# Edge and threshold tests as bytes in four planes of a word, turned by one fp32 transpose, with masks by shift and AND

## The chip, the cores and the metric

The kernel runs on one core of a Trainium2 chip. The metric is device time in microseconds (us), from the start to the end of one execution. The text calls TensorE PE, VectorE DVE, ScalarE ACT, GpSimd POOL and SyncE SP. A weight load of PE is its loading of the stationary operand of a matmul.

## The reference

A graph attention layer over 4096 nodes with 128 features, and behind it a layer of eight small expert networks.

```python
x = x + gnn(layernorm(x), h0, a, temp, adj)
x = x + ffn(layernorm(x)[None], ...)[0]

def gnn(x, h0, a, temp, adj):
    e = leaky_relu(x @ a[:F] + (x @ a[F:]).T, 0.2)       # 4096 x 4096 of rank 1 + 1
    U = softmax(where(adj > 0, e, -9e15), axis=1)
    prop_u = U @ x                                       # first propagation
    rowsum = sum(U * 0.5 * U, axis=1)
    feat = soft_threshold(mix(x, prop_u, rowsum, temp), 1e-6)
    pu = U @ feat                                        # second propagation
    return mix(feat, pu, h0, rowsum, temp)
def ffn(x, ...):      # 8 experts, top 2 by the router, gelu, 128 -> 256 -> 128
```

The leaky relu has only two slopes, so an entry of exp(e) is one of two products: a factor of the row times a factor of the column, the positive pair where the sum of the two logits is above zero, the negative pair elsewhere. U @ x is therefore two matrix products whose left sides are masks: edge and positive, edge and negative. The kernel never forms U.

## The kernel before

The 4096 rows are eight superblocks of 512 rows (four row tiles). The 4096 columns are 32 column tiles of 128; four of them make a chunk, the unit in which `adj` is loaded (1 MB, two slots in `stage`).

**Stage 1 (first propagation), about 54 to 430 us.** For each superblock and each pair of column tiles: ACT (L451) and DVE (L602) turn a chunk of `adj` into bf16 ones and zeros in `nat` (a Sign of three row tiles, a comparison of the fourth). PE transposes them into PSUM, eight 128x128 bf16 transposes for a pair (`turn`, L998). DVE compares the row thresholds with the column logit and adds the edge (`codes`, L670): a byte of 0, 1 or 2 in `edges`, which is kept for the second propagation. ACT makes the positive mask (L459) and DVE the negative mask (L681) of each column tile as bf16 in `ring`, scaled by the power of two of the column factor. PE multiplies (`sums`): for each column tile, row tile and sign one matmul with 256 columns of `v` (L1014) and one with 6 columns of `sq` (L1018, the sums of the softmax and of its squares), both with the mask as the stationary operand. When a superblock is done, ACT (L470) and DVE (L690) empty the four accumulators; the next superblock's first matmuls wait for that (`acc_free`). POOL then works out the softmax sums and the features of the 512 rows (L342 to L400), while PE is in the next superblock.

**What sets the order.** Every engine has its own program, written out by hand, with semaphores between them. `ring` holds four column tiles. SP issues in one queue the chunks of `adj`, the thresholds, the rows of `x` and the store of the features: the store of a superblock's features (L230), which waits for POOL, stands ahead of the first two chunks of the superblock after the next. In the first superblock ACT, DVE and POOL also split `x` into the fp16 halves of `v` (L482, L659, L334 to L337).

**Stage 2 (second propagation and experts), about 430 to 920 us.** `propagate(s, front, tail)` runs 16 pairs of column tiles: masks again from the stored bytes, 16 matmuls of 256 columns for a pair, and between them the attention's end, layer norm, router and experts of the two superblocks before (L1099, L1111). In its first call ACT and DVE split the features into `v`; in its second, DVE also splits the expert weights (L787 to L792).

Of the kernel before, what the change touches and what calls it, by code (L numbers as in the profile page):

```python
# [26 lines left out]
P = 128  # L27
N = 4096
F = 128
T = N // P  # L30
SB = 4
# [10 lines left out]
HEADROOM = 60.0  # L42
VS = 512.0
QS = 2.0 ** -60
# [4 lines left out]
U8 = mybir.dt.uint8  # L49
U32 = mybir.dt.uint32  # L50
# [5 lines left out]
def program(nc, x, adj, h0, a, temp, gamma, beta, Wr, br, W1, b1, W2, b2, out):  # L56
    with ExitStack() as ctx:
# [3 lines left out]
        def sem(name):  # L61
# [15 lines left out]
        ring = sb("ring", [P, 2, 4, W], BF16)  # L77
# [7 lines left out]
        kpow = sb("kpow", [P, 3, T])  # L85
# [5 lines left out]
        f2 = sb("f2", [P, T])  # L91
        meancol = sb("meancol", [P, 1])
# [18 lines left out]
        natb = nat[:].bitcast(BF16).rearrange("p (c t w) -> p c t w", c=2, t=SB)  # L111
# [3 lines left out]
        hT = [nat[:, 0:1024].rearrange("p (k w) -> p k w", k=HH),  # L115
              sb("hT1", [P, HH, W])]
        w1s = [part.rearrange("p k (e h) -> p (k e) h", h=H) for part in hT]
        z = sb("z", [P, 2, W], F16)
        bound = sb("bound", [P, 8])
        x2 = sb("x2", [P, SB, F])  # L120
# [37 lines left out]
        gt_done, gt2_done, tp_done, code_done = sem("gt_done"), sem("gt2_done"), sem("tp_done"), sem("code_done")  # L158
        pos_ready, neg_ready, ring_free = sem("pos_ready"), sem("neg_ready"), sem("ring_free")
# [23 lines left out]
        BP = JB // 2  # L183
# [16 lines left out]
        def _(sp):  # L200
# [11 lines left out]
            def next_chunks(s, b):  # L212
                for c in range(2):

                    sp.wait_ge(gt_done, s * (2 * B) + (2 * b + c - 1))
                    sp.wait_ge(gt2_done, s * (2 * B) + (2 * b + c - 1))
                    chunk(s, b, c)
# [41 lines left out]
            sp.wait_ge(gt_done, 2 * B * S)  # L259
            sp.wait_ge(gt2_done, 2 * B * S)  # L260
            sp.wait_ge(code_done, 2 * S * PAIRS)
# [12 lines left out]
            with sp.Fori(0, S, 1) as s:  # L274
                sp.wait_ge(out_ready, s + 1)
                sp.dma_start(out_v[:, ds(s * SB, SB), :], x2[:]).then_inc(out_done, 16)
                sp.wait_ge(out_done, s * 16 + 16)
                sp.sem_inc(x2_free, 1)
# [7 lines left out]
        def _(pool):  # L286
# [26 lines left out]
            nc.gpsimd.tensor_scalar(pf[:, 19:21], pf[:, 13:15], QS, None, ALU.mult)  # L313
# [14 lines left out]
            nc.gpsimd.tensor_copy(wts[:, :, 2], pf[:, 11])  # L328
            nc.gpsimd.tensor_tensor(wts[:, :, 1], pf[:, 10], pf[:, 10], ALU.mult)
            nc.gpsimd.tensor_tensor(wts[:, :, 3], pf[:, 11], pf[:, 11], ALU.mult)  # L330
# [25 lines left out]
            def row_scales(s):  # L356
# [5 lines left out]
                nc.gpsimd.tensor_scalar(loc[:, 11], loc[:, 10], 0.5 / QS, None, ALU.mult)  # L362
# [69 lines left out]
        def _(act):  # L432
# [15 lines left out]
            def edge_signs(c, landed):  # L448

                act.wait_ge(adj_in[c], landed)  # L450
                nc.scalar.activation(natb[:, c, 0:SB - 1], adjc[:, c, 0:SB - 1], ACT.Sign).then_inc(gt_done, 1)  # L451

            def positive_masks(s, jt, pair, p, coded=False):

                for q in range(2):
                    if not coded:
                        act.wait_ge(code_done, pair * 2 + (q + 1))
                    act.wait_ge(ring_free, pair * 2 + (q + 1))
                    nc.scalar.activation(ring[:, 0, (2 * p + q) % 4, :],  # L459
                                               edges[:, ds((jt + q) * N + s * W, W)], ACT.Relu,  # L460
                                               bias=kpow[:, 1, ds(jt + q, 1)], scale=kpow[:, 0, ds(jt + q, 1)]
                                         ).then_inc(pos_ready, 1)

            def evacuate(s, pairs, weights):
# [3 lines left out]
                act.wait_ge(ring_free, pairs * 2 + RING)  # L468
# [17 lines left out]
            def step(s, b, prev=None, first=False, last=False):  # L486
                n = s * B + b
                edge_signs(1, n * 16 + 16)
                for p in range(BP):
                    if p == BP // 2 and not last:  # L490
                        edge_signs(0, n * 16 + 32)
                    if first:
                        high_parts(xn, b * JB + 2 * p, QUARTERS[0:3])
                    positive_masks(s, b * JB + 2 * p, n * BP + p, p)
                    if prev is not None and p == 0:
                        evacuate(prev, s * PAIRS, row_weight)

            def superblock(s, first=False, last=False):
                step(s, 0, None if first else s - 1, first=first)
                for b in range(1, B):  # L500
                    step(s, b, first=first, last=last and b == B - 1)

            edge_signs(0, 16)

# [5 lines left out]
            act.wait_ge(parts_ready, 1)  # L510
            superblock(0, first=True)
# [14 lines left out]
            def propagate(s, front, tail):  # L526


                for p in range(PAIRS):
# [8 lines left out]
                    if s is not None:  # L538
                        positive_masks(s, 2 * p, (s + S) * PAIRS + p, p, coded=True)
# [22 lines left out]
        def _(dve):  # L562
# [36 lines left out]
            def edge_signs(c, landed):  # L599

                dve.wait_ge(adj_in[c], landed)
                nc.vector.tensor_scalar(natb[:, c, SB - 1], adjc[:, c, SB - 1], 0.0, None,  # L602
                                        ALU.is_gt).then_inc(gt2_done, 1)

            edge_signs(0, 16)

# [12 lines left out]
            nc.vector.tensor_copy(f2[:], pf[:, 2])  # L619

# [4 lines left out]
            nc.vector.tensor_scalar(pf[:, 5], pf[:, 4], 0.2, HEADROOM, ALU.mult, ALU.add)  # L625
            nc.vector.tensor_scalar(pf[:, 7], pf[:, 6], 0.2, None, ALU.mult)
            dve.drain()
            nc.vector.tensor_scalar(pf[:, 4], pf[:, 4], HEADROOM, None, ALU.add)
# [6 lines left out]

            fac = pf[:, 8:10].bitcast(U32)
            nc.vector.tensor_scalar(pf[:, 13:15].bitcast(U32), fac, 0x7F800000, None, ALU.bitwise_and)
            nc.vector.tensor_scalar(pf[:, 15:17].bitcast(U32), fac, 0x007FFFFF, 0x3F800000,
                                    ALU.bitwise_and, ALU.bitwise_or)
            dve.drain()  # L640
            nc.vector.tensor_copy(kpow[:, 0], pf[:, 13])
            nc.vector.tensor_scalar(kpow[:, 1], pf[:, 13], -2.0, None, ALU.mult)
            nc.vector.tensor_copy(kpow[:, 2], pf[:, 14])
            nc.vector.tensor_scalar(mant[:], pf[:, 15:17], VS, None, ALU.mult)
# [19 lines left out]
            def codes(s, b, n, p):  # L664


                dve.wait_ge(tp_done, n * BP + (p + 1))
                for q in (2 * p, 2 * p + 1):
                    jt = b * JB + q
                    nc.vector.scalar_tensor_tensor(  # L670
                        edges[:, ds(jt * N + s * W, W)], thr[:, 1, :], f2[:, ds(jt, 1)],
                        tp[p % 2][:].bitcast(F16)[:, (q % 2) * W:(q % 2 + 1) * W], ALU.is_lt, ALU.add
                    ).then_inc(code_done, 1)

            def negative_masks(s, jt, pair, p, coded=False):

                for q in range(2):
                    dve.wait_ge(ring_free, pair * 2 + (q + 1))
                    if not coded:
                        dve.wait_ge(code_done, pair * 2 + (q + 1))  # L680
# [498 lines left out]
```

## Time and profile before

| | |
|---|---|
| median of the runs | 924.08 us |
| the profiled execution: span from first to last instruction | 924.2 us |
| PE busy / weight loads busy | 835.7 (90%) / 715.0 (77%) us |
| DVE / ACT / POOL busy | 731.0 (79%) / 664.6 (72%) / 197.9 (21%) us |
| read from HBM / written | 83.91 / 4.21 MB |

The profiled execution has no time listed beside its span; the two numbers above differ by 0.1 us, so the span stands for it. In the rows below, L12 is line 12 of the kernel, times are us unless marked ns. A busy PE is not a PE at its peak: matmuls are pipelined and their ends are modelled, so the distance from the start of one to the start of the next (the pitch) is what counts. The same goes for a merged row "x4": its length less the length of one instruction, divided by three, is the pitch.

### The profile page before, as it was taken

To read this page: it belongs to the slowest core of one execution; us is meant where nothing else is said; L and a number is where in the kernel's file an instruction comes from. 1 tells how busy PE (TensorE), PEld (TensorE's weight loads), DVE (VectorE), ACT (ScalarE), POOL (GpSimd) and SP (SyncE) were. 2 spreads that over 40 slices of the span, in tenths; PEclk is the share of its full clock that TensorE was granted. 3 is DMA by queue.
4 is the path that set the end of the run, shared out by engine and by line. 5 is a ranking of instruction groups with operands and counts; after the bars stand their busy time and mean duration, and the time that the engine had idled before them with its cause. 6 is when DMAs were issued, how large, how long until landed. Compare 5 with 4: busy or idle time off the path is not lost.

```text
span 924.2 us, 27523 instructions
## 1 busy us (share of the span) xinstructions
PE 835.7 (90%) x8931; PEld 715.0 (77%) x8931; DVE 731.0 (79%) x1942; ACT 664.6 (72%) x921; POOL 197.9 (21%) x339
## 2 busy tenths in 40 slices
PE   1658899999999999998698999999999999999978
PEld 1647788888888888887576788888888888788846
DVE  7579999999999999998989676685867758577653
ACT  3378878787878787877677668677676877768543
POOL 2086151515151515151610101001010010101000
PEclk9679999999999999999999999999999999999979
DMA  6144566666666666654020101001010010100000
GB/s 183 60 148 139 186 203 199 203 198 201 201 197 203 194 204 193 195 160 127 24 75 6 36 2 46 1 11 34 11 34 0 11 34 11 34 0 24 22 12 12
DMA packets 58214, 88.60 MB, mean 96 GB/s; under 512 B 2712, under 2 KB 21696, under 8 KB 58176
## 3 DMA queue, kind: packets, MB, share of 16 engines
q1 hardware_dynamic: 56048, 81.82, 28.2%
q0 software_dynamic: 2128, 6.31, 2.3%
q8 instruction: 19, 0.31, 0.1%
q14 instruction: 19, 0.16, 0.1%
HBM read 83.91 MB, written 4.21 MB: 95 GB/s over the span
## 4 chain that ended last, share of the span: by engine, by line
PE 73%; DVE 14%; issue 4%; DVEq 3%; ACT 3%; DMA 1%; POOLq 1%; POOL 1%; SPq 0%; ACTq 0%
PE bank L1014 43%; PE bank L1111 12%; PE bank L1099 7%; PE bank L998 5%; DVE ring L681 3%; DVE v L659 2%; DVE edges L670 2%; DVE identb L880 1%; PE bank L987 1%; PE bank L1018 1%; PE bank L1081 1%; ACT ring L459 1%; DMA edges<-in_x 1%; PE bank L980 1%; DVEq L658 1%
## 5 line engine op out<-in xcount | busy, mean ns | idle before, releaser
L1014 PE MATMUL bank<-v,ring 128*128 128x256 f16 (+1 forms) x4096 | 550.2, 273 | 40.3 <-DVE ring L681 20.3
L459 ACT ACTIVATE ring<-edges,kpow 128x512 bf16 (+1 forms) x512 | 399.4, 809 | 114.4 <-PE bank L1018 39.2
L1014 PEld LDWEIGHTS bank<-v,ring 128*128 128x128 bf16 x4096 | 396.2, 98 | 107.9 <-issue 43.2
L1018 PE MATMUL bank<-sq,ring 128*128 (+1 forms) x2048 | 284.6, 167 | 0.0
L681 DVE TENSOR_SCALAR ring<-edges,kpow 128x512 bf16 (+1 forms) x512 | 249.4, 533 | 15.1 <-PE bank L1014 8.2
L670 DVE SCALAR_TENSOR_TENSOR edges<-thr,f,bank 128x512 f32 (+1 forms) x256 | 177.8, 740 | 22.9 <-PE bank L998 22.4
L1018 PEld LDWEIGHTS bank<-sq,ring 128*128 128x128 bf16 x2048 | 192.2, 96 | 3.6
L900 DVE SCALAR_TENSOR_TENSOR x<-bank,identb,x 128x128 f32<-128x128 f32 x256 | 72.0, 344 | 75.2 <-PE bank L1111 74.7
L1099 PE MATMUL bank<-z,stage 128*128 128x512 f16 x384 | 95.4, 385 | 0.9 <-DVE z L798 0.4
L451 ACT ACTIVATE nat<-stage 128x1536 bf16<-128x1536 f32 x64 | 94.1, 1470 | 0.9 <-DVEq L645 0.9
L998 PE MATMUL bank<-identb,nat 128*128 128x128 bf16 x1024 | 78.7, 220 | 13.5 <-POOLq L325 13.5
L419 POOL DMA_DIRECT2D xs<-in_x x8 | 6.4, 797 | 369.9 <-DVEq L891 304.2
L522 ACT ACTIVATE nat<-bank,bcol,bound 128x512 f32<-128x512 f32 x64 | 46.3, 773 | 40.4 <-PE bank L1099 40.3
L522 ACT ACTIVATE hT<-bank,bcol,bound 128x512 f32<-128x512 f32 x64 | 46.6, 779 | 39.6 <-PE bank L1099 39.6
L998 PEld LDWEIGHTS bank<-identb,nat 128*128 128x128 bf16 x1024 | 59.6, 98 | 15.5 <-issue 13.8
L1111 PEld LDWEIGHTS bank<-stage,nat 128*128 128x128 f32 x512 | 62.8, 193 | 4.8 <-issue 0.3
L1111 PEld LDWEIGHTS bank<-stage,hT 128*128 128x128 f32 x512 | 61.6, 192 | 5.3 <-ACT hT L522 1.8
L1111 PE MATMUL bank<-stage,hT 128*128 128x128 f32 x512 | 62.4, 275 | 1.6 <-ACT hT L522 1.6
L1099 PEld LDWEIGHTS bank<-z,stage 128*128 128x128 f16 x384 | 37.7, 99 | 33.7 <-issue 2.1
L1111 PE MATMUL bank<-stage,nat 128*128 128x128 f32 x512 | 62.8, 276 | 0.0
L342 POOL TENSOR_TENSOR loc<-loc,wts 128x16 f32<-128x16 f32 x8 | 3.4, 419 | 197.3 <-DVEq L692 197.3
L602 DVE TENSOR_SCALAR nat<-stage 128x512 bf16<-128x512 f32 x64 | 27.7, 433 | 3.0 <-issue 2.6
(184 smaller groups left out, 644.7 us busy)
## 6 DMA issues: line engine op xcount, KB each, us to landing
stage<-in_adj SPq DMA_DIRECT2D x64, 1024.0 KB, 5.5
edges<-in_x SPq DMA_DIRECT2D x4, 512.0 KB, 6.0
thr<-thr_dram SPq DMA_DIRECT2D x8, 256.0 KB, 5.5
xs<-in_x SPq DMA_DIRECT2D x8, 256.0 KB, 5.6
feat_dram<-xs SPq DMA_DIRECT2D x8, 256.0 KB, 4.7
xs<-in_x POOLq DMA_DIRECT2D x8, 256.0 KB, 3.3
nat<-in_L_gnn_h POOLq DMA_DIRECT2D x8, 256.0 KB, 4.0
nat<-feat_dram POOLq DMA_DIRECT2D x8, 256.0 KB, 3.8
```

The source lines that it names most:

```text
L451: nc.scalar.activation(natb[:, c, 0:SB - 1], adjc[:, c, 0:SB - 1], ACT.Sign).then_inc(gt_done, 1)
L459: nc.scalar.activation(ring[:, 0, (2 * p + q) % 4, :], edges[:, ds((jt + q) * N + s * W, W)], ACT.Relu, bias=kpow[:, 1, ds(jt + q, 1)], sc ...
L522: nc.scalar.activation(hT[e % 2][:, k, :], hb[k][:], ACT.Gelu, bias=bcol[:, e, k:k + 1], scale=bound[:, 6:7]).then_inc(h_ready, 1)
L602: nc.vector.tensor_scalar(natb[:, c, SB - 1], adjc[:, c, SB - 1], 0.0, None, ALU.is_gt).then_inc(gt2_done, 1)
L670: nc.vector.scalar_tensor_tensor(edges[:, ds(jt * N + s * W, W)], thr[:, 1, :], f2[:, ds(jt, 1)], tp[p % 2][:].bitcast(F16)[:, (q % 2) * W ...
L681: nc.vector.tensor_scalar(ring[:, 1, (2 * p + q) % 4, :], edges[:, ds((jt + q) * N + s * W, W)], 2.0, kpow[:, 2, ds(jt + q, 1)], ALU.is_eq ...
L900: ins = nc.vector.scalar_tensor_tensor(x2[:, t, :], yb[(e + 1) % 2][:, t * F:(t + 1) * F], wf[:, 0, t, e:e + 1], x2[:, t, :], ALU.mult, AL ...
L998: tr = nc.tensor.transpose(tp[p % 2][:].bitcast(BF16)[:, q * W + t * P:q * W + (t + 1) * P], natb[:, (p * 2) // CH % 2, t, k * P:(k + 1) * ...
L1014: mm = nc.tensor.matmul(acc[t][:, g * 2 * F:(g + 1) * 2 * F], lhs, v[:, g, ds(jt + q, 1), :], start=lead and g == 0, stop=False, skip_grou ...
L1018: mm = nc.tensor.matmul(sqb[:, o:o + 6], lhs, sq[:, ds(jt + q, 1), g, :], start=lead and g == 0 and t == 0, stop=False, skip_group_check=True)
L1099: mm = nc.tensor.matmul(hb[k][:], w1[:, i, e, k * P:(k + 1) * P], z[:, j], start=(i + j == 0), stop=(i == 1))
L1111: mm = nc.tensor.matmul(yb[(e + 1) % 2][:, t * F:(t + 1) * F], hT[e % 2][:, k, t * P:(t + 1) * P], w2s[:, e, k, :], start=(k == 0), stop=( ...
```

## The change

A chunk's four column tiles are now the four bytes of a 32-bit word. ACT writes the edge test of a whole chunk as bytes of 0 or 127, plane by plane (a Relu with a factor of 2^64). One fp32 transpose turns the word, so four column tiles at once. The threshold test is made as bytes of 0 or 127 too, two planes by ACT and two by DVE (`conditions`), ahead of time. `codes` is one instruction for a chunk: condition word XOR 0x07070707, AND the turned word. A mask is a shift of that word and an AND with a word that holds the column's power of two (`kword`); one such instruction of 512 words makes the masks of two column tiles as the two bf16 halves of a word, and DVE makes both signs. ACT makes no masks. `ring` now holds four such halves, eight column tiles. PE takes every second bf16 of it as its stationary operand. A step of stage 1 is a chunk (`J`), and all eight are written out. The second half of the expert weights lies in `thr`, and their splitting in the second call of `propagate` comes earlier (pairs 4, 5, 6, 8 for 6, 8, 10, 11), since `thr` is used again.

```diff
-        ring = sb("ring", [P, 2, 4, W], BF16)
+        ring = sb("ring", [P, 4, 2, W], U32)
+        natw = nat[:, 0:1024].rearrange("p (c t w) -> p c t w", c=2, t=SB)
+        natb = nat[:, 0:1024].bitcast(I8).rearrange("p (c t w b) -> p c t b w", c=2, t=SB, b=CH)
+        condw = nat[:, 1024:2048].bitcast(U32).rearrange("p (c w) -> p c w", c=2)
+        words = edges[:].bitcast(U32)
+        halves = ring[:].bitcast(BF16).rearrange("p r g (w l) -> p r g l w", l=2)
...
-                nc.scalar.activation(natb[:, c, 0:SB - 1], adjc[:, c, 0:SB - 1], ACT.Sign).then_inc(gt_done, 1)
-            def positive_masks(s, jt, pair, p, coded=False):
...
+                nc.scalar.activation(natb[:, c], adjc[:, c].rearrange("p t (b w) -> p t b w", b=CH), ACT.Relu,
+                                     scale=SAT).then_inc(gt_done, 1)
+            def conditions(c, J):
+                for k in ACT_PLANES:
+                    ins = nc.scalar.activation(condi[:, c, k], thr[:, 1, :], ACT.Relu,
+                                               bias=f2s[:, CH * J + k:CH * J + k + 1], scale=-CSAT)
+                ins.then_inc(cond_act, 1)
...
+            def step(s, J, prev=None, first=False, last=False):
+                if first:
+                    high_parts(xn, J * CH, QUARTERS[0:3])
+                    high_parts(xn, J * CH + 2, QUARTERS[0:3])
+                if not (last and J == NB - 1):
...
+                        act.wait_ge(code_done, s * NB + J)
...
+                    conditions((J + 1) % 2, (J + 1) % NB)
+                if not (last and J >= NB - 2):
+                    act.wait_ge(tp_done, s * NB + (J + 1))
+                    edge_signs(J % 2, s * (8 * NB) + 16 * ((J + 2) // 2 + 1))
+                if prev is not None:
+                    evacuate(prev, s * PAIRS, row_weight)
...
+            def conditions(c, J):
+                for k in DVE_PLANES:
+                    ins = nc.vector.tensor_scalar(condb[:, c, k], thr[:, 1, :], f2[:, CH * J + k:CH * J + k + 1],
+                                                  127.0, ALU.is_lt, ALU.mult)
+                ins.then_inc(cond_dve, 1)
+            def codes(s, J):
...
+                nc.vector.scalar_tensor_tensor(words[:, ds(s * W + J * N, W)], condw[:, J % 2], 0x07070707,
+                                               tp[J % 2][:].bitcast(U32), ALU.bitwise_xor,
+                                               ALU.bitwise_and).then_inc(code_done, 1)
+            def masks(s, half, p):
+                J, h = p // 2, p % 2
...
+                dve.wait_ge(ring_free, half + 1)
+                for g in range(2):
+                    by, op = shifts[g][h]
+                    ins = nc.vector.tensor_scalar(ring[:, p % 4, g], words[:, ds(s * W + J * N, W)], by,
+                                                  kword[:, g, J, h:h + 1], op, ALU.bitwise_and)
+                ins.then_inc(masks_ready, 1)
...
+            def turn(c, n):
+                pe.wait_ge(gt_done, n)
+                for t in range(SB):
+                    tr = nc.tensor.transpose(tp[c][:, t * P:(t + 1) * P], natw[:, c, t], ident[:])
                 tr.then_inc(tp_done, 1)
...
+            def sums(s, half, p, first, squares, before=0):
+                pe.wait_ge(masks_ready, half + 1)
+                for l in range(2):
+                    jt = p // 2 * CH + p % 2 + 2 * l
...
-                            lhs = ring[:, g, (2 * p + q) % 4, t * P:(t + 1) * P]
+                            lhs = halves[:, p % 4, g, l, t * P:(t + 1) * P]
...
+            def step(s, J, last=False):
+                if not (last and J >= NB - 2):
+                    pe.wait_ge(code_done, s * NB + (J + 1))
+                    turn(J % 2, s * NB + (J + 3))
+                pe.wait_ge(v_done, 2 * J + 2)
+                pe.wait_ge(quarter_done, 2 * J + 2)
+                for p in (2 * J, 2 * J + 1):
+                    sums(s, s * PAIRS + p, p, p == 0, True)
...
-                            pe.wait_ge(v2_done, p + 1)
+                            pe.wait_ge(v2_done, p // 2 * 2 + 2)
...
-                    if tail is None and p in (6, 8, 10, 11):
-                        split_weights((6, 8, 10, 11).index(p))
+                    if tail is None and p in (4, 5, 6, 8):
+                        split_weights({4: 2, 5: 3, 6: 0, 8: 1}[p])
```

PE, at the head of a superblock of stage 1, before (`nat` holds the edges, `bank` is PSUM, L993 and L1027 are waits):

```order
L993 ISA
L998 MATMUL bank<-identb,nat 128x128 x8
L1006 REGISTER_ALU
L1011 REGISTER_ALU
L1014 MATMUL bank<-v,ring 128x256
L1018 MATMUL bank<-sq,ring 128x6
```

and after the change:

```order
L1014 REGISTER_ALU
L1016 MATMUL bank<-ident,nat 128x128 x4
L1021 ISA
L1027 ISA
L1030 MATMUL bank<-v,ring 128x256
L1034 MATMUL bank<-sq,ring 128x6
```

Before, eight transposes stand ahead of two column tiles; now four stand ahead of four column tiles. The matmuls behind them are the same in number and shape.

DVE, one chunk of the first superblock, before (L659 splits `x` into `v`):

```order
L602 TENSOR_SCALAR nat<-stage 128x512
L670 SCALAR_TENSOR_TENSOR edges<-thr,f,bank 128x512 x2
L659 SCALAR_TENSOR_TENSOR v<-edges,mant,v 128x128 x3
L681 TENSOR_SCALAR ring<-edges,kpow 128x512 x2
L670 SCALAR_TENSOR_TENSOR edges<-thr,f,bank 128x512 x2
L659 SCALAR_TENSOR_TENSOR v<-edges,mant,v 128x128 x3
L681 TENSOR_SCALAR ring<-edges,kpow 128x512 x4
```

and after:

```order
L696 SCALAR_TENSOR_TENSOR edges<-nat,bank 128x512
L686 TENSOR_SCALAR nat<-thr,f 128x512 x2
L708 TENSOR_SCALAR ring<-edges,kword 128x512 x2
L678 SCALAR_TENSOR_TENSOR v<-edges,mant,v 128x128 x3
L708 TENSOR_SCALAR ring<-edges,kword 128x512 x2
L678 SCALAR_TENSOR_TENSOR v<-edges,mant,v 128x128 x3
```

For a chunk, four codes become one, the edge test goes, two conditions come, and there are four masks as before, now of both signs.

ACT, one chunk of the first superblock, before:

```order
L451 ACTIVATE nat<-stage 128x1536
L482 ACTIVATE v<-edges,mant 128x128 x3
L459 ACTIVATE ring<-edges,kpow 128x512 x2
L482 ACTIVATE v<-edges,mant 128x128 x3
L459 ACTIVATE ring<-edges,kpow 128x512 x2
```

and after, with the row of the step ahead:

```order
L470 ACTIVATE nat<-thr,f2s 128x512 x2
L492 ACTIVATE v<-edges,mant 128x128 x6
L470 ACTIVATE nat<-thr,f2s 128x512 x2
L464 ACTIVATE nat<-stage 128x4x4x128
L492 ACTIVATE v<-edges,mant 128x128 x6
```

The four masks are gone; two conditions have come, and the edge test covers four row tiles where it covered three.

## Rows read from the trace of the kernel before

**Rows 1.** Stretches: window, length, busy PE PEld DVE ACT POOL (instructions), granted clock, DMA

```profile
54.50:108.50 54.00, 46.35 (x640) 39.80 (x640) 49.92 (x115) 44.84 (x80) 27.82 (x45) 0.96 0.46 146
...
154.60:200.50 45.90, 43.59 (x640) 38.66 (x640) 42.55 (x80) 36.67 (x46) 16.92 (x29) 1.00 0.63 199
...
430.30:467.00 36.70, 28.46 (x220) 23.58 (x220) 35.49 (x96) 26.67 (x53) 18.76 (x30) 0.91 0.14 44
467.00:513.00 46.00, 39.21 (x320) 31.71 (x319) 41.83 (x138) 34.32 (x50) 2.58 (x3) 0.96 0.14 41
```

**Rows 2.** PE's instructions in order (start, length, what); last, the page's group (mean ns)

```profile
202.18 0.27 PE L1014 MATMUL bank<-v,ring 128*128 128x256 f16 x1
202.29 0.17 PE L1018 MATMUL bank<-sq,ring 128*128 128x6 bf16 x1
...
203.12 0.61 PE L998 MATMUL bank<-identb,nat 128*128 128x128 bf16 x8
...
L998 PE MATMUL bank<-identb,nat 128*128 128x128 bf16 x1024 | 78.7, 220 | 13.5 <-POOLq L325 13.5
```

**Rows 3.** Who waited for whom, PE, 108.5 to 384.1 us: total, times, longest

```profile
PE bank L1014 <- DVE t L690: 6.2, 7, 0.9
PE bank L1014 <- ACT ring L459: 4.6, 6, 0.8
PE bank L1014 <- DVE ring L681: 2.9, 6, 0.5
```

**Rows 4.** Instructions in order, PE in stage 2, fp32 stationary operands

```profile
496.25 0.60 PE L1061 MATMUL bank<-ident,t 128*128 128x128 f32 x4
500.18 0.96 PE L1067 MATMUL bank<-wrs,thr 128*128 128x8 f32 x8
```

**Rows 5.** Instructions in order, DVE: stage 1, then two small ones

```profile
400.11 3.93 DVE L681 TENSOR_SCALAR ring<-edges,kpow 128x512 bf16 x4
...
404.29 2.71 DVE L670 SCALAR_TENSOR_TENSOR edges<-thr,f,bank 128x512 f32 x4
...
412.13 1.67 DVE L681 TENSOR_SCALAR ring<-edges,kpow 128x512 bf16 x4
...
40.00 0.19 DVE L638 TENSOR_SCALAR edges<-edges 128x64 uint32<-128x64 uint32 x1
...
40.53 0.19 DVE L644 TENSOR_SCALAR mant<-edges 128x64 f32<-128x64 f32 x1
```

**Rows 6.** Instructions in order, ACT in stage 1

```profile
405.06 3.00 ACT L459 ACTIVATE ring<-edges,kpow 128x512 bf16<-128x512 uint8 x4 [2.29 <-DVE edges L670]
407.97 1.47 ACT L451 ACTIVATE nat<-stage 128x1536 bf16<-128x1536 f32 x1
```

**Rows 7.** A superblock's features, in order; last, the page's row of DMA issues

```profile
292.29 0.28 PE L1014 MATMUL bank<-v,ring 128*128 128x256 f16 x1 [0.90 <-DVE t L690]
...
313.38 1.28 POOL L400 TENSOR_TENSOR xs<-xs,t 128x512 f32<-128x512 f32 x1
...
314.68 0.40 SPq L230 DMA_DIRECT2D feat_dram<-xs  x1
...
stage<-in_adj SPq DMA_DIRECT2D x64, 1024.0 KB, 5.5
```

**Rows 8.** Instructions in order, start of the first superblock

```profile
54.57 0.39 PE L1014 MATMUL bank<-v,ring 128*128 128x256 f16 x1 [1.66 <-POOLq L338]
...
55.98 0.43 POOL L337 TENSOR_TENSOR v<-edges,v 128x128 f16<-128x128 f32 x1
```

**Rows 9.** Stage 1's end: one step of the chain that ended last, then PE

```profile
422.55 4.14 DMA stage<-feat_dram
...
430.37 0.48 PE L1014 MATMUL bank<-v,ring 128*128 128x256 f16 x2 [2.93 <-DVE t L690]
```

**Rows 10.** Who waited for whom, PE: 467 to 513 us, then 513 to 870

```profile
PE bank L1014 <- DVE ring L681: 3.5, 2, 2.4
...
PE bank L1075 <- DVE identb L883: 2.9, 6, 0.5
```

More of the change, by code:

```diff
@@ L484, in high_parts @@
                 ins.then_inc(hi_done, 1)
[L486 to L496, printed above, removed]
+            def step(s, J, prev=None, first=False, last=False):
[3 more added lines that the diff above has]
+                if not (last and J == NB - 1):
+                    if first and J == 0:
+                        act.wait_ge(thr_free, 1)
+                    else:
+                        act.wait_ge(code_done, s * NB + J)
+                    if J == NB - 1:
+                        act.wait_ge(thr_free, s + 2)
+                    conditions((J + 1) % 2, (J + 1) % NB)
[4 more added lines that the diff above has]
+                    evacuate(prev, s * PAIRS, row_weight)
             def superblock(s, first=False, last=False):
                 step(s, 0, None if first else s - 1, first=first)
[L500 to L501 removed]
+                for J in range(1, NB):
+                    step(s, J, first=first, last=last)
             edge_signs(0, 16)
+            edge_signs(1, 16)
             act.wait_ge(f1_turned, 1)
@@ L662, in low_parts @@
                 return ins
[L664 to L680, printed above, removed]
-                    nc.vector.tensor_scalar(ring[:, 1, (2 * p + q) % 4, :],
-                                                  edges[:, ds((jt + q) * N + s * W, W)], 2.0,
-                                                  kpow[:, 2, ds(jt + q, 1)], ALU.is_equal, ALU.mult
-                                            ).then_inc(neg_ready, 1)
+            def conditions(c, J):
[3 more added lines that the diff above has]
+                ins.then_inc(cond_dve, 1)
@@ L734, in superblock, with step @@
                 dve.drain().then_inc(thr_free, 1)
-                step(s, 0, None if first else s - 1, first=first)
-                if first:
-                    for b in range(1, B):
-                        step(s, b, first=True)
-                    return
-                with dve.Fori(1, B - 1 if last else B, 1) as b:
-                    step(s, b)
-                if last:
-                    step(s, B - 1, last=True)
+            def step(s, J, prev=None, first=False, last=False):
+                codes(s, J)
+                if J == NB - 1 and not last:
+                    thresholds(s + 1)
+                if not (last and J == NB - 1):
+                    conditions((J + 1) % 2, (J + 1) % NB)
+                dve.wait_ge(code_done, s * NB + (J + 1))
+                for p in (2 * J, 2 * J + 1):
+                    masks(s, s * PAIRS + p, p)
+                    if first:
+                        low_parts(xn, 2 * p, p + 1, (), QUARTERS[0:3]).then_inc(v_done, 1)
+                if prev is not None:
+                    read_squares(s)
+                    combine(prev, prev * SB, row_weight).then_inc(combined, 1)
+                if J == 1 and not first:
+                    invert_sums(s - 1)
+            def superblock(s, first=False, last=False):
+                step(s, 0, None if first else s - 1, first=first)
+                for J in range(1, NB):
+                    step(s, J, first=first, last=last)
+            thresholds(0)
+            conditions(0, 0)
             superblock(0, first=True)
```

172 lines of the change are left out of this document (68 added, 104 removed).

## The prediction

> **What bounds the kernel now.** Of the profile I read busy time by stretch first, then PE's instructions in order, then who waited for whom. One superblock of stage 1 takes 45.9 us at a granted clock of 1.00 (2.4 GHz), with PE busy for 43.6, DVE for 42.6 and ACT for 36.7 [rows 1]: three engines near their limit. Seven pairs of a wide and a narrow matmul lie between 202.18 and 203.12, so a pair takes 0.134: 0.11 from wide to narrow, 0.024 from narrow to wide [rows 2]. A superblock has 256 pairs, 34.4 us. Eight bf16 transposes take 0.61, one alone 0.22, so their pitch is 0.056 [rows 2]; 128 of them are 7.1. In six superblocks PE waits 6.2 for the accumulators, 4.6 for ACT's masks and 2.9 for DVE's [rows 3], 2.3 in each. That makes 43.8; the other 2.1 I can't place and keep. So stage 1 is PE's own work with small waits. Stage 2 starts with two calls in which DVE is the limit, busy 35.5 of 36.7 and 41.8 of 46.0 us [rows 1]; after them PE runs nearly without a gap, with 2.9 us of waits from 513 to 870 [rows 10].
>
> **PE in stage 1.** The matmuls stay. The nearest fp32 transposes are L1061's: four in 0.60, of which one's own 0.27 (as L1014's), so a pitch of 0.11 [rows 4]. A superblock has 32 of them, 3.5 us for 7.1. What waits for ACT's and DVE's masks should go, since both engines get less to do. DVE's codes have a pitch of (2.71 - 0.7) / 3 = 0.67, its masks of (1.67 - 0.44) / 3 = 0.41 [rows 5]. A chunk will take one code at 0.7 and six instructions of the mask's kind, 3.2 us. ACT's masks have a pitch of (3.00 - 0.81) / 3 = 0.73, its edge test takes 1.47 for 1536 elements [rows 6], so about 1.9 for 2048; a chunk is two conditions and one test, 3.4 us. PE needs (34.4 + 3.5 + 2.1) / 8 = 5.0 for a chunk. The wait for the accumulators stays, 1.0 a superblock: PE's own period would be 41.0.
>
> **What is late next.** PE now turns a chunk two chunks ahead, where it turned a pair two pairs ahead, so the first chunk of the next superblock must be tested when PE begins its seventh step of eight. On SP's queue that chunk stands behind the store of the features. After PE's start of a superblock at 292.29, POOL's last step ends at 314.66 and the store is issued by 315.08, 22.8 later; a chunk lands in 5.5 [rows 7], and its test takes 1.9: 30.2. Two steps are left, 10.0, and the handing over of the accumulators, 1.0 to 1.3: 41.3. The two bounds fall together, and I take 41.5. Six superblocks give 6 x (45.9 - 41.5) = 26 us.
>
> **First superblock.** It takes 54.0 [rows 1]. PE now waits for two odd column tiles of `v` from POOL, and the second comes at 56.41 (55.98 + 0.43), not before 54.57 [rows 8]; POOL also gets two small steps at about 0.4. The start moves by 2.9. In DVE's 49.9 busy us [rows 1], 24 codes of 0.67 and 8 edge tests of 0.41 go, 16 conditions of 0.41 come: 37. In ACT's 44.8, 32 masks of 0.73 and 8 tests of 1.47 go, 16 conditions and 8 tests of 1.9 come: 36. So PE sets the pace with 40.0, some 2 more at the cold clock of the start (0.96 over this stretch [rows 1]), and 1.0 at the end: 43 + 2.9 for 54.0, **8 us less**.
>
> **Last superblock.** From 384.0 (start of the seventh period after the first) to 430.37 it is 46.3. Of these, 2.9 is the wait for DVE behind a load of features that is issued only at 422.55, when the last codes are made [rows 9]. DVE will make the last codes well ahead of PE, so that the load is hidden: 40.0 + 1.3, **5 us less**.
>
> **Stage 2.** A mask instruction covers two column tiles for one sign, where it covered one tile for one of both signs, so DVE has as many as before (32 in a call); ACT has none. In the first call DVE sets the pace, as before. PE now waits for `v` in fours of column tiles: 0 to 2 us at the end, I take 1.2 more. In the second call PE waits 3.5 for DVE's masks [rows 10]; a ring twice as long lets DVE be further ahead, I take 2 less (0 to 3.5). Splitting the weights earlier is the same work on the same engine: 0, covered by DVE's backlog there; uncovered it would cost the two pieces moved ahead, 2.5. From 513 to 870 the 2.9 us that PE waits for the expert weights [rows 10] should shrink with ACT free: 2 less. Together 3 less. DMA bytes stay.
>
> **Sum.** 26 + 8 + 5 + 3 = 42 us off 924.2, the span of the profiled execution (0.1 above the median): **882 us**. Its own range is 864 to 900: 17 less if the 2.1 that I could not place goes too, 18 more if POOL's features take 3 us longer. That can be: four masks of DVE take 3.93 us beside POOL and 1.67 without [rows 5], so the two hold each other up. The Trainium skill (SBUF — State Buffer, section Who interferes with whom) says that a DVE instruction in a two-port mode locks POOL out for its whole length; the trace agrees with a holding-up, and by that rule more instructions of this kind beside POOL give the upper end.
>
> **Prices that no row shows.** (a) PE's stationary operand in steps of two bf16. From below nothing: the bf16 load today is hidden in the 0.024 from narrow to wide. From above 0.11, the pitch of L1067 [rows 4], whose matmuls of 8 columns show little but the load of an fp32 operand (0.96 / 8 = 0.12 at most). I take 0.024, because the elements are still two bytes wide and as many as in L1018, the nearest row. (b) 32-bit shift and AND on 512 words. Between 0.41 and the 0.67 of a two-operand instruction; I take 0.41, since the bitwise L638 and the arithmetic L644 take 0.19 each on 64 words [rows 5], and at 0.67's pace L638 would take 0.03 more. (c) Byte writes four bytes apart on ACT and DVE: from nothing to twice the time; I take nothing, as L670 writes bytes at no visible price, though side by side.
>
> **Rivals.**
> - *The weight load doubles.* If it takes 0.024 more, each pair becomes 0.158: 6.1 us a superblock, PE's period 47.1, 5.6 above 41.5 in seven and 6.1 in the first: 882 + 45 = **927**. In stage 2 it hides under the 0.109 of a wide matmul. For it speaks that no row has such a step, against it that nothing in the count changes. The Trainium skill (TensorE: Matmul & The Clock Gate, section Weight-path perf modes — Fast Weight Load (FWL) and DoubleRow) says that weights other than fp32 are read 32 bits at a time, two bf16 to a read, and that a column step of up to 1,024 elements keeps this path. By its first half, half of every read is lost here and the sum is 927; by its second nothing changes and it is 882. No run here shows which.
> - *The weight load falls to the fp32 pace*, 0.11 in both places: a pair is 0.22, 22 us more a superblock, period 63: 882 + 7 x 21.5 + 22 = **1055**. This is the mechanism on the slower side: the gain of 42 us is used up where the load adds more than about 0.022 to each of the 2048 pairs.
> - *Byte writes cost ACT twice.* A chunk then takes ACT 6.8, above PE's 5.0; with 1.6 for the accumulators that is 56 a superblock, 14.5 above 41.5, and ACT's 36 in the first become 63, 20 above PE's 43: **1004**. ACT decides as soon as its chunk passes 5.0.
> - *Masks at 0.67.* A chunk takes DVE 4.2, still under 5.0; but in the first superblock DVE's 37 become 45, 2 above PE's 43, and the two calls where DVE sets the pace get 8 and 6 longer: **898**, inside the forecast's own range. L638 speaks against it.
>
> **Chances.** Forecast (864 to 900) 0.60; faster than that 0.04; masks at 0.67 0.07; doubled load 0.11; fp32 pace 0.06; ACT's bytes 0.06; small losses that end between 906 and 942, 0.06. A measurement tells about 2% from no change: under 905.6 is faster, over 942.6 slower. Faster 0.60 + 0.04 + 0.07 = 0.71, within 2% 0.11 + 0.06 = 0.17, slower 0.06 + 0.06 = 0.12. The range reaches from 862 to 928, to leave out the slower cases and a part of the doubled load.
>
> **What would show it.** PE: turns of four at a pitch of 0.11; wide to wide 0.134 (0.158 or 0.22 for the rivals); a period of 41 to 42 with about 1 us of wait for the accumulators and up to 3 for ACT's edge test at the seventh chunk, behind POOL's store. DVE: masks at 0.4, codes at 0.7. ACT: tests near 1.9, conditions near 0.75. Stage 1's end near 390. The prediction is wrong if the pitch of a pair changes, or if PE waits for masks in stage 1.

## The result, and the profile after

The change makes the kernel 1.1% faster: 914.03 us in the median of four runs (909.79 to 915.67), against 923.58 of the kernel before beside it, ratio 0.989 with a 95% interval of 0.987 to 0.992. That is within the 2% that the prediction counts as no change. One of the kernel before's four runs was a slow one of 1179.57; the ratio leaves it out, and without it the median is 923.08. The forecast was 882. The profiled execution took 914.15 and its span is 912.5 us; the forecast was summed from spans, so 912.5 is the number to hold beside 882. In the changed kernel the sums are L1030 and L1034, the turn L1016, ACT's edge test L464 and conditions L470, DVE's conditions L686, codes L696 and masks L708, POOL's features L355 to L413, SP's loads of `adj` L223 and its store of the features L242.

A period is the time from a superblock's first sums to the next one's. Busy time by stretch, columns as in [rows 1]: first superblock, one of the six in the middle, last superblock, first and second call of stage 2:

```profile
58.89:100.29 41.40, 40.53 (x544) 36.12 (x545) 33.65 (x86) 36.27 (x55) 28.46 (x42) 0.94 0.62 199
...
287.60:334.73 47.13, 41.29 (x545) 36.40 (x545) 31.86 (x64) 32.61 (x30) 17.97 (x29) 0.93 0.61 195
380.20:421.63 41.43, 37.23 (x533) 33.66 (x534) 33.31 (x71) 26.09 (x35) 19.75 (x33) 1.00 0.51 162
421.63:458.30 36.67, 30.20 (x222) 25.58 (x223) 35.61 (x98) 7.77 (x27) 17.74 (x26) 0.83 0.05 15
458.30:504.00 45.70, 37.90 (x316) 30.48 (x315) 38.85 (x128) 7.28 (x11) 2.58 (x3) 0.98 0.14 41
```

The first superblock takes 41.4 for 54.0 and the last came down to 41.4 too. But the six in the middle, 45.9 before, have periods of 46.65 in the mean (100.29 to 380.20), while in the one shown no engine is busy for more than 41.3; DVE has 31.9 where it had 42.6. Who waited for whom there says why (PE, 100.29 to 380.20: total, times, longest):

```profile
PE bank L1016 <- ACT nat L464: 29.7, 6, 5.6
PE bank L1030 <- DVE t L716: 5.1, 6, 0.9
```

The small waits for masks of [rows 3] are gone. In their place stands one wait of about 5 us in each of the six, for ACT's edge test, ahead of the turn of the seventh step. SP's own waits name what the test is late for, in stage 1 before, and after:

```profile
SPq L230 <- POOL xs L400: 8.6, 7, 1.5
```

```profile
SPq L242 <- POOL xs L413: 81.2, 7, 11.9
```

In the kernel before, SP came to the store of the features about when POOL had made them (1.2 us of waiting each); now it stands there 11.6 us each, and behind it in its queue stands the load that the edge test needs. One superblock in order of time, the rows of PE, POOL, SP and ACT together (start, length, what, idle time before and what ended it), to compare with [rows 7]:

```profile
287.60 0.28 PE L1030 MATMUL bank<-v,ring 128*128 128x256 f16 x1 [0.85 <-DVE t L716]
...
292.38 0.20 POOL L364 TENSOR_TENSOR loc<-loc 128x4 f32<-128x4 f32 x1 [2.07 <-DVE loc L729]
...
298.84 2.72 POOL L394 TENSOR_SCALAR xs<-xs,loc 128x128 f32<-128x128 f32 x4 [0.17 <-issue]
...
310.47 1.51 POOL L413 TENSOR_TENSOR xs<-xs,t 128x512 f32<-128x512 f32 x1
...
312.01 0.40 SPq L242 DMA_DIRECT2D feat_dram<-xs  x1
312.94 0.97 SPq L223 DMA_DIRECT2D stage<-in_adj  x2
...
318.77 2.46 ACT L464 ACTIVATE nat<-stage 128x2048 int8<-128x2048 f32 x1 [9.05 <-DMA stage<-in_adj]
...
321.29 1.11 PE L1016 MATMUL bank<-ident,nat 128*128 128x128 f32 x4 [4.99 <-ACT nat L464]
...
328.46 0.64 PE L1016 MATMUL bank<-ident,nat 128*128 128x128 f32 x4
...
333.24 0.63 PE L1016 MATMUL bank<-ident,nat 128*128 128x128 f32 x4
...
334.73 0.28 PE L1030 MATMUL bank<-v,ring 128*128 128x256 f16 x1 [0.85 <-DVE t L716]
```

Read from PE's start at 287.60: the store is issued by +24.8 (312.41), the chunk landed at +31.2, is tested at +33.6 and turned at +33.7. The seventh step then takes 7.17 us (321.29 to 328.46), the eighth 4.78, and 1.49 pass until the next superblock's sums: 47.1. The clock is low in the seventh step. The stall, the first 4.7 us behind it, and the seventh and eighth step (columns as above):

```profile
316.00:321.29 5.29, 0.30 (x6) 0.13 (x3) 1.37 (x4) 2.52 (x2) 0.00 (x0) 0.86 0.98 349
...
321.29:326.00 4.71, 4.71 (x35) 3.65 (x36) 1.52 (x3) 4.71 (x5) 0.00 (x0) 0.50 0.68 215
...
321.29:328.46 7.17, 7.17 (x68) 5.80 (x69) 2.40 (x5) 6.62 (x6) 0.00 (x0) 0.63 0.76 226
328.46:333.24 4.78, 4.78 (x72) 4.39 (x69) 0.88 (x2) 1.04 (x1) 0.00 (x0) 1.00 0.88 298
```

After the idle 5.0 us PE works at a granted clock of 0.50 (1.2 GHz) in all of the first 4.7: the four transposes at 321.29 take 1.11 us, at 333.24 0.63. The whole step has 0.63, the next one 1.00 (2.4 GHz) again. In the six superblocks this step took 7.13, 7.16, 6.11, 6.67, 7.17 and 6.23, 6.75 in the mean, which is 2.0 more than 4.78. So the stall costs 5.1 itself and, as it seems here, 2.0 once more through the clock; an experiment below shows that it does.

What a single operation costs came out as follows, first on PE, in order:

```profile
297.06 0.63 PE L1016 MATMUL bank<-ident,nat 128*128 128x128 f32 x4
...
297.67 0.27 PE L1030 MATMUL bank<-v,ring 128*128 128x256 f16 x1
297.77 0.17 PE L1034 MATMUL bank<-sq,ring 128*128 128x6 bf16 x1
297.80 0.27 PE L1030 MATMUL bank<-v,ring 128*128 128x256 f16 x1
```

and of the page's groups (busy us and mean ns, then idle time before and what ended it):

```profile
L464 ACT ACTIVATE nat<-stage 128x2048 int8<-128x2048 f32 x64 | 160.9, 2516 | 63.2 <-DMA stage<-in_adj 62.5 <-PE bank L1016 0.7
L470 ACT ACTIVATE nat<-thr,f2s 128x512 int8<-128x512 f32 x128 | 101.3, 864 | 6.8 <-DVEq L740 6.8
...
L686 DVE TENSOR_SCALAR nat<-thr,f 128x512 uint8<-128x512 f32 x128 | 74.8, 639 | 1.0
```

A pair of sums takes 0.13 as in [rows 2], and the four transposes have the 0.11 of [rows 4]. ACT's test takes 2.52.

### The profile page after: what moved, and what is told of

It is laid out like the page before. It is cut to its first block, busy times and chain, and to the rows that moved or that the text cites. A ratio compares the mean times of both kernels' runs of the same rounds, so it can differ in the third digit from the quotient of the medians.

```text
span 912.5 us, 21684 instructions
## 1 busy us (share of the span) xinstructions
PE 809.5 (89%) x8163; PEld 694.8 (76%) x8163; DVE 645.3 (71%) x1816; ACT 438.4 (48%) x537; POOL 213.3 (23%) x341
## 4 chain that ended last, share of the span: by engine, by line
PE 62%; DVE 9%; POOLq 8%; POOL 6%; issue 5%; DMA 4%; ACT 2%; DVEq 2%; SPq 1%; ACTq 0%
PE bank L1030 35%; PE bank L1123 12%; PE bank L1111 8%; DMA stage<-in_adj 4%; PE bank L1016 2%; ACT nat L464 2%; DVE ring L708 2%; DVE v L678 1%; POOLq L412 1%; PE bank L1008 1%; POOL xs L394 1%; PE bank L1093 1%; POOL xs L413 1%; POOLq L410 1%; POOLq L408 1%
## 5 line engine op out<-in xcount | busy, mean ns | idle before, releaser
L1030 PE MATMUL bank<-v,ring 128*128 128x256 f16 x4096 | 545.8, 276 | 29.6 <-DVE v L678 10.7
L1030 PEld LDWEIGHTS bank<-v,ring 128*128 128x128 bf16 x4096 | 404.8, 100 | 95.2 <-issue 11.6
L1034 PE MATMUL bank<-sq,ring 128*128 128x6 bf16 x2048 | 286.2, 169 | 0.0
L708 DVE TENSOR_SCALAR ring<-edges,kword 128x512 uint32 (+1 forms) x512 | 246.6, 533 | 40.9 <-PE bank L1034 33.4
L1034 PEld LDWEIGHTS bank<-sq,ring 128*128 128x128 bf16 x2048 | 198.8, 97 | 0.9
L464 ACT ACTIVATE nat<-stage 128x2048 int8<-128x2048 f32 x64 | 160.9, 2516 | 63.2 <-DMA stage<-in_adj 62.5
L921 DVE SCALAR_TENSOR_TENSOR edges<-bank,identb,edges 128x128 f32<-128x128 f32 x256 | 72.0, 344 | 86.8 <-PE bank L1123 86.5
L470 ACT ACTIVATE nat<-thr,f2s 128x512 int8<-128x512 f32 x128 | 101.3, 864 | 6.8 <-DVEq L740 6.8
L1111 PE MATMUL bank<-edges,stage 128*128 128x512 f16 x384 | 95.4, 385 | 0.9 <-DVE edges L819 0.4
L1016 PE MATMUL bank<-ident,nat 128*128 128x128 f32 x256 | 44.6, 302 | 44.5 <-ACT nat L464 29.7
L686 DVE TENSOR_SCALAR nat<-thr,f 128x512 uint8<-128x512 f32 x128 | 74.8, 639 | 1.0
L696 DVE SCALAR_TENSOR_TENSOR edges<-nat,bank 128x512 uint32 (+1 forms) x64 | 43.2, 675 | 34.9 <-PE bank L1016 31.5
L1123 PEld LDWEIGHTS bank<-stage,edges 128*128 128x128 f32 x512 | 61.6, 192 | 5.3 <-ACT edges L544 1.8
L1016 PEld LDWEIGHTS bank<-ident,nat 128*128 128x128 f32 x256 | 29.8, 152 | 46.5 <-ACT nat L464 30.8
L1123 PE MATMUL bank<-stage,edges 128*128 128x128 f32 x512 | 62.4, 275 | 1.6 <-ACT edges L544 1.6
L1111 PEld LDWEIGHTS bank<-edges,stage 128*128 128x128 f16 x384 | 37.7, 99 | 33.7 <-issue 2.1
L355 POOL TENSOR_TENSOR loc<-loc,wts 128x16 f32<-128x16 f32 x8 | 1.8, 225 | 165.2 <-DVEq L718 165.2
```

The lines of the kernel that those rows point to most:

```text
L464: nc.scalar.activation(natb[:, c], adjc[:, c].rearrange("p t (b w) -> p t b w", b=CH), ACT.Relu, scale=SAT).then_inc(gt_done, 1)
L470: ins = nc.scalar.activation(condi[:, c, k], thr[:, 1, :], ACT.Relu, bias=f2s[:, CH * J + k:CH * J + k + 1], scale=-CSAT)
L686: ins = nc.vector.tensor_scalar(condb[:, c, k], thr[:, 1, :], f2[:, CH * J + k:CH * J + k + 1], 127.0, ALU.is_lt, ALU.mult)
L696: nc.vector.scalar_tensor_tensor(words[:, ds(s * W + J * N, W)], condw[:, J % 2], 0x07070707, tp[J % 2][:].bitcast(U32), ALU.bitwise_xor, ...
L708: ins = nc.vector.tensor_scalar(ring[:, p % 4, g], words[:, ds(s * W + J * N, W)], by, kword[:, g, J, h:h + 1], op, ALU.bitwise_and)
L921: ins = nc.vector.scalar_tensor_tensor(x2[:, t, :], yb[(e + 1) % 2][:, t * F:(t + 1) * F], wf[:, 0, t, e:e + 1], x2[:, t, :], ALU.mult, AL ...
```

## The experiments

All versions ran with the kernel before beside them; ratios are to it. Two theories stood against each other. **Theory A:** the loop through the features (PE's start, POOL, SP's store, the load behind it, ACT's test, PE's seventh step) sets the period, and the stall costs a second time through the clock. **Rival B:** the test or the load is late by itself.

**Chunks first.** SP's store goes behind the two chunks that it stood ahead of (the diffs of this section are shortened).

```diff
 def superblock(s, first=False, last=False, store=True):
     if not first:
         next_chunks(s, 0)
+        if store: store_features(s - 2)
         rows(s - 1)
     ...
     next_chunks(s, 3)
-    if not first:
-        store_features(s - 1)
...
+superblock(1, store=False)
-with sp.Fori(1, S - 1, 1) as s:
+with sp.Fori(2, S - 1, 1) as s:
...
+store_features(S - 2)
 rows(S - 1)
```

> The changed kernel with one edit in SP's queue: the store of a superblock's features stands behind the first two chunks of the superblock after the next, not ahead of them. Theory A (the loop through the features): in the changed kernel PE stands still 4.6 to 5.8 us ahead of the turn at its seventh step in each of six superblocks, since that chunk is issued only after POOL's features, and its next step takes 7.2 instead of 4.8 at a granted clock of 0.50. With the chunk issued early both go: the six periods fall from 46.7 to 39.5 to 41, about 6 x 6.4 = 38 us, to 872 to 882, and the wait for ACT's edge test at the seventh step is gone. Rival B (what is late is ACT's edge test itself, 2.5 us where 1.9 was forecast, or the load of 1 MB): the test still comes last, the periods stay above 45 and the time at 908 to 915.

It took 870.62 us, ratio 0.942 (0.940 to 0.943), just under the range of theory A. PE's waits in the six superblocks (100.25 to 337.74) and one of them by stretch:

```profile
PE bank L1032 <- DVE t L718: 5.9, 7, 0.9
```

```profile
258.65:298.25 39.60, 38.75 (x545) 34.99 (x545) 32.23 (x64) 32.73 (x30) 18.48 (x29) 1.00 0.75 238
```

The only wait left, 0.8 a superblock, is the handing over of the accumulators. In order of time ACT's test of the seventh step's chunk, SP's store of the features and PE's turn of that chunk:

```profile
280.65 2.52 ACT L466 ACTIVATE nat<-stage 128x2048 int8<-128x2048 f32 x1
...
283.73 0.40 SPq L242 DMA_DIRECT2D feat_dram<-xs  x1
...
287.21 0.63 PE L1018 MATMUL bank<-ident,nat 128*128 128x128 f32 x4
```

The test ends at 283.17, before the store is even issued, and PE takes the chunk at 287.21. Six periods fell from 46.65 to 39.58: 42.4 of the 43.4 us between the two medians. Rival B falls: the test still takes 2.52 and the load 5.5 in the median.

**The same edit in the kernel before.**

> The kernel before with the same edit in SP's queue. Theory A: there PE needs 43.8 of its own and waits for ACT and DVE a little everywhere; the loop through the features ends in time, so nothing changes: 921 to 926. Rival (the order of SP's queue cost as much before, so that the change isn't what made it bind): 6 x 3 us or more less, under 908.

It took 924.26, ratio 1.000 (0.998 to 1.001). There the order of the queue cost nothing; it began to cost with the change. Two rows of the kernel before, of the superblock that starts at 292.29, show the slack:

```profile
318.03 6.00 SPq L210 DMA_DIRECT2D stage<-in_adj  x2
...
331.50 0.61 PE L998 MATMUL bank<-identb,nat 128*128 128x128 bf16 x8
```

SP issued the load behind the store only 2.95 us after it, since it waited for ACT's and DVE's tests to free the slot in `stage`, and PE turned the first pair of that chunk at +39.2. After the change PE asks for the chunk at +28.6 where nothing holds it up (287.21 above).

**Filling the stall.** PE does 36 matmuls more ahead of the turn of the seventh step (`filled` is set for superblocks 1 to 6).

```diff
 pe.wait_ge(code_done, s * NB + (J + 1))
+if filled and J == NB - 2:
+    for _ in range(36):
+        nc.tensor.matmul(bank[7][:, 0:2 * F], identb[:], v[:, 0, 0, :], start=True, stop=True)
 turn(J % 2, s * NB + (J + 3))
```

> The changed kernel with 36 more matmuls of 256 columns into an unused PSUM bank ahead of the turn at the seventh step of superblocks 1 to 6 (results not used), about 4 us of work in a stall of 4.6 to 5.8. The chunk comes no sooner. Theory A says that the stall costs a second time through the clock: with PE at work in it the granted clock stays near 1.00, the step behind it takes 4.8 for 7.2, and 6 x 2.4 = 14 us go: 897 to 903. Rival (the step behind is slow for another reason, its masks for one, or the clock falls all the same): 912 to 916.

It took 901.53, ratio 0.976 (0.972 to 0.979). One of the stalls and the step behind it, by stretch:

```profile
309.84:315.27 5.43, 4.09 (x40) 3.41 (x37) 1.72 (x5) 2.53 (x2) 0.00 (x0) 1.00 1.01 367
315.27:320.07 4.80, 4.80 (x69) 4.40 (x69) 2.28 (x5) 4.80 (x5) 0.00 (x0) 1.00 0.70 220
```

The chunk comes no sooner (turned at +34.0), yet the step behind it takes 4.80 at a clock of 1.00. It did so in five of the six superblocks (6.30 in the other), whose periods are 44.97 in the mean against 46.63 of the same five in the changed kernel. So PE, doing more, ends sooner, and the stall does cost a second time through the clock. That is 8 us over the six, not the 14 expected; the rest of the 12.5 between the medians lies in stretches that this edit doesn't touch (1.8 before the first superblock's end, 2.3 in stage 2) and is no finding. That 901.53 lies in the range expected is in part luck.

**Bytes side by side.**

```diff
-natb = ... .rearrange("p (c t w b) -> p c t b w", c=2, t=SB, b=CH)
+natb = ... .rearrange("p (c t b w) -> p c t b w", c=2, t=SB, b=CH)
-condb = ... .rearrange("p (c w b) -> p c b w", c=2, b=CH)
+condb = ... .rearrange("p (c b w) -> p c b w", c=2, b=CH)     # condi alike
```

> The changed kernel with the bytes of the edge test (ACT) and of the conditions (ACT and DVE) written side by side instead of four bytes apart; the four planes of a word are left out of order, so the masks are others, with the same work. If bytes four apart have a price, ACT's test falls from 2.52 us to 1.9, ACT's conditions from 0.81 to 0.73, DVE's from 0.64 (mean of one) to about 0.6 or less. By theory A the test then comes 0.6 sooner in six periods: 4 us less, 908 to 912. If they have no price, all durations stay and the time stays at 914.

```profile
L464 ACT ACTIVATE nat<-stage 128x2048 int8<-128x2048 f32 x64 | 121.9, 1907 | 100.7 <-DMA stage<-in_adj 97.5
...
L470 ACT ACTIVATE nat<-thr,f2s 128x512 int8<-128x512 f32 x128 | 84.9, 714 | 9.4 <-DVEq L740 9.4
...
L686 DVE TENSOR_SCALAR nat<-thr,f 128x512 uint8<-128x512 f32 x128 | 72.5, 606 | 1.0
```

ACT pays for bytes four apart: 0.61 us of a test (32% on top of 1.91), 0.15 of a condition. DVE hardly does (639 to 606 ns). The time is 910.32, ratio 0.983 (0.980 to 0.986), 3.7 below the changed kernel; the two intervals just miss each other. In the profiled runs the seventh step's turn came 0.5 sooner in the mean of the six superblocks (+33.20 for +33.66), but the periods differ by only 0.2 (46.43), since the step behind the stall took 6.99 for 6.75. So the price of the bytes is shown. Of the 3.7 us only 6 x 0.2 = 1.3 are seen in the periods, so what the price is worth in time is not shown.

**The turn behind the sums.**

```diff
 def step(s, J, last=False):
-    if not (last and J >= NB - 2):
-        pe.wait_ge(code_done, s * NB + (J + 1))
-        turn(J % 2, s * NB + (J + 3))
     ...
     for p in (2 * J, 2 * J + 1):
         sums(s, s * PAIRS + p, p, p == 0, True)
+    if not (last and J >= NB - 2):
+        pe.wait_ge(code_done, s * NB + (J + 1))
+        turn(J % 2, s * NB + (J + 3))
```

> The changed kernel, SP's queue as it was, with one edit on PE: in each step of stage 1 the turn of the chunk two steps ahead stands behind the sums of the step, not ahead of them. Theory A: the loop through the features isn't shorter (the chunk is tested about 33.7 us after PE's start of the superblock), but PE asks for it about 4.8 later, at about 33.5; the stall of 4.6 to 5.8 shrinks to under 1 us, the clock stays up, and the six periods fall from 46.7 to 39.6 to 41: 872 to 882, as far as the early chunk brought it. Then it is the deeper look-ahead of the change that made the loop bind. Rival (the turn is needed that early: codes and masks of DVE come late behind it, 0.5 us and more a step): periods of 43 and more, over 895.

It took 888.67, ratio 0.962 (0.959 to 0.964): between the two. PE's waits over the six superblocks (104.26 to 354.99):

```profile
PE bank L1030 <- DVE t L716: 8.2, 6, 2.3
PE bank L1030 <- DVE ring L708: 5.1, 8, 0.7
```

The wait for the edge test is gone with SP's queue as it was, and the periods are 41.8. So PE's asking for the chunk sooner, the deeper look-ahead, made the loop bind, as theory A says. The rival had its part too: the masks now come late in eight places, the accumulators wait longer, and the first superblock takes 44.85 where it took 41.40. The time is above the 872 to 882 that theory A gave, since it had no price for these. Asking later for the chunk is worth 25 us, loading it earlier 43.

**Three edits that the profiles pointed to**, all on the version with the chunks first. The first lets PE begin a step with the even column tiles, the second has ACT make all high halves of `v` in the first call of stage 2; a third version has all three:

```diff
-pe.wait_ge(quarter_done, 2 * J + 2)
 for p in (2 * J, 2 * J + 1):
+    if p % 2:
+        pe.wait_ge(quarter_done, 2 * J + 2)
     sums(s, s * PAIRS + p, p, p == 0, True)
```

```diff
-HI_ACT = [3 if 5 < p < 11 else 2 for p in range(PAIRS)]
+HI_ACT = [4] * PAIRS
```

> The version with the first two chunks ahead of the store, and PE's wait for POOL's odd column tiles of v moved to the second half of each step of stage 1 (the first half uses only even tiles). In the first superblock PE's first sums begin at 58.98, when POOL's second odd tile is done; with the edit its first half, 16 pairs at 0.134 (at half the clock 0.27) = 2.2 to 4.3 us, runs ahead of that. Expected 2 to 4.5 us less than the 870.6 of that version: 866 to 869. Rival (POOL, which then makes a chunk's two odd tiles in 4.8 to 5.0, keeps the pace of the first superblock): 870 to 871.

> The version with the first two chunks ahead of the store, and all high halves of v in the first call of stage 2 made by ACT, which stood idle for 19.6 us there; DVE, whose v and masks PE waits for, loses 27 instructions of 0.2: 5.3 us. If DVE sets the pace of that call, 4 to 5.5 us go: 865 to 867. Rival (ACT's halves of the last four tiles come late, or PE's own work or the last load of features binds at once): 869 to 871.

> The last three edits together (chunks ahead of the store, odd tiles waited for in the second half of a step, high halves by ACT). They lie in different stretches, so their gains should add: 861 to 865.

They took 865.80 (0.937, 0.935 to 0.939), 866.45 (0.936, 0.934 to 0.938) and, together, **861.08** (0.930, 0.928 to 0.933): 7.0% faster than the kernel before. The first came out just under its forecast, the other two within theirs. In the version with all three PE's first sums no longer wait for POOL; the second half of the step does, for 1.01 in the first step, where with the chunks first alone PE waited 5.03:

```profile
52.62 1.11 PE L1018 MATMUL bank<-ident,nat 128*128 128x128 f32 x4 [14.77 <-POOLq L340]
...
58.56 0.28 PE L1032 MATMUL bank<-v,ring 128*128 128x256 f16 x1 [1.01 <-POOLq L353]
```

and from 376 to 460 PE waits 6.5 for DVE's `v` where it waited 11.4, though 7.0 for masks where it waited 5.6 (first row: with the chunks first alone, 379.16 to 462; second: all three):

```profile
PE bank L1032 <- DVE v L680: 11.4, 6, 4.2
```

```profile
PE bank L1032 <- DVE v L680: 6.5, 2, 4.1
```

## Why the prediction was wrong

**The step that failed is "What is late next".** It named the right loop and summed it to 41.3. It is 47.1 in the superblock shown, and 46.65 in the mean of six. Against the 41.5 taken that is 5.15 x 6 = 31 us, the whole distance from 882 to the span of 912.5. Term by term:

| | forecast | measured (287.60 to 334.73) |
|---|---|---|
| PE's start to the store issued | 22.8 | 24.8 |
| load behind it | 5.5 | 6.4 |
| edge test, turn | 1.9 | 2.5 |
| seventh and eighth step | 10.0 | 7.17 + 4.78 |
| handing over of the accumulators | 1.0 to 1.3 | 1.5 |

- *POOL, 2.0.* In the kernel before, a superblock's features end 22.3 to 22.5 after PE's start in all six, in the changed one 24.4 to 24.9. Of the 2.0 in the superblock shown, 0.75 is DVE's reciprocal, for which POOL waits until +4.78 (before +4.03); 0.77 lies in the small steps up to L394, and 0.5 behind. That DVE's instructions hold POOL up had been seen, and put at up to 3 us, at the upper end of the range, not into the sum. With the turn behind the sums, POOL and DVE have the same instructions at other times, and the features end 21.7 to 23.1 after PE's start, in the superblock at 271.20 with the reciprocal as late as here (+4.78). L394's four steps then take 1.76 with DVE idle, against 2.72 above beside two conditions and masks of DVE:

```profile
281.11 1.76 POOL L394 TENSOR_SCALAR xs<-xs,loc 128x128 f32<-128x128 f32 x4 [0.17 <-issue]
...
282.95 0.69 DVE L696 SCALAR_TENSOR_TENSOR edges<-nat,bank 128x512 uint32 x1 [1.70 <-PE bank L1016]
```

  This speaks for DVE's work beside POOL as the cause of the last two parts, though no run changes that alone. The Trainium skill (SBUF — State Buffer, section Who interferes with whom) names DVE's two-port instructions as what locks POOL out; which of DVE's instructions here are of that kind no run shows.
- *The load, 0.9.* 0.5 passes on SP between the store and the chunk (312.41 to 312.94), where the forecast put none; the other 0.4 is a load longer than the median of 5.5.
- *The test, 0.6.* This is the byte price: ACT writes bytes four apart at 2.52, side by side at 1.91, the very 1.9 of the forecast. It had taken the lower end from L670, a row of DVE; the price holds for ACT and not for DVE.
- *The clock, 2.0.* The seventh step took 2.4 more than the eighth; both together took 2.0 more than forecast, since a step at the full clock is 4.78 and not 5.0. The loop had no term for it, though [rows 1] show 0.91 and 0.96 where PE had gaps. Filling the stall brought the step back to 4.80.

The sum put PE's own period (41.0) and the loop (41.3) side by side as equal. Of two bounds that fall together the later one counts, so errors only add. PE's own period was even shorter, 39.6: eight steps of 4.78 are 38.2 where 40.0 was forecast, so of the 2.1 that could not be placed 1.8 went. Most of it had been waiting, as far as the trace shows: in the kernel before the shortest steps of a pair of column tiles took 2.60 from turn to turn, sixteen of them 41.6, and the other 4.3 of a period of 45.9 lay in longer steps, 2.0 more than the waits that [rows 3] count. Its going gained nothing here. The lower end of 864, which lets the 2.1 go, had left out that the loop would still stand at about 41. With the loop cut the time is 870.6, 11 below the forecast and inside its own range. The 914 itself lies in the band of small losses (906 to 942), which was given a chance of 0.06; the wide range holds it only because it was drawn for the doubled load, which did not come.

**What held.** The stationary operand in steps of two costs nothing: a pair takes 0.134. With that the rivals of the doubled load and of the fp32 pace fall; of what the Trainium skill says (TensorE: Matmul & The Clock Gate, section Weight-path perf modes — Fast Weight Load (FWL) and DoubleRow) this bears out that a column step keeps the path, and not the reading by which half of every 32-bit read is lost. The fp32 transposes have 0.11. DVE's masks follow at 0.41 where POOL rests (326.26 and 326.67), and codes take 0.68 in the mean. PE has no waits for masks in the six superblocks. ACT's bytes cost a third more and not twice, so ACT's chunk (3.8 from one test to the next, 289.30 to 293.12) stays under PE's 4.8. Three stretches came out near their forecasts by luck. The first superblock ended 8.3 sooner (100.29 for 108.58), forecast 8, but its start moved 4.3 for 2.9 and it took 41.4 for 43. The last takes 41.4 for 41.3, but PE is busy for only 37.2 of it where 40.0 was forecast, since its last two steps turn nothing, and then waits 4.2 for DVE's `v` where 1.3 was forecast:

```profile
421.63 0.27 PE L1030 MATMUL bank<-v,ring 128*128 128x256 f16 x1 [4.20 <-DVE v L678]
```

Stage 2 is 2.9 shorter, forecast 3, but not by its terms: the waits for masks in its second call rose from 3.5 to 7.0 where 2 less was forecast, those for the expert weights fell from 2.9 to nothing.

## What to carry to other kernels

When a change takes work off the engine that bounds a stage, add up each loop that runs through another queue, from the engine's start to the load that it will ask for: where a store that waits for a slow engine stands ahead of that load, deeper look-ahead turns slack into a stall. An edit to the issue order was worth 43 us here and nothing before the change; the change by itself was worth 10. Where two bounds come out equal, count the later one with its upper prices, and price a stall with the slow clock behind it.

## What the runs showed of the hardware

- PE's stationary operand read as every second bf16 costs no more than one read side by side: 0.134 for a wide and a narrow matmul in both.
- ACT's byte output four bytes apart: 2516 ns for 2048 elements, 1907 side by side. DVE's: 639 and 606 ns for 512.
- After about 5 us of idle time PE began again at a granted clock of 0.50: the next step took 6.1 to 7.2 us for 4.8. With 36 matmuls of no use in the idle time it took 4.80 at 1.00, and the kernel was faster.
- POOL's four steps of L394 took 1.76 us with DVE idle and 2.72 beside DVE's conditions and masks.
